# Four adjacency layers on one core: attention's diagonals move to GpSimd, its weights and inputs for what follows are loaded earlier, and the node GRU's tail is reordered

**Trace summary.** How to read it: one execution, slowest core, us unless ns; L and a number is a source line. 1 busy time by engine, 2 the same in 40 slices (tenths; PEclk the granted TensorE clock), 3 DMA queues, 4 the chain that set the end, 5 groups by cost and what they waited for, 6 DMA issues and landing times. The chain is left out here.

```text
span 2627.6 us, 51804 instructions
## 1 busy us (share of the span) xinstructions
PE 2455.5 (93%) x21389; PEld 2238.0 (85%) x21389; DVE 1609.9 (61%) x2394; ACT 1203.2 (46%) x1373; POOL 741.8 (28%) x920
## 2 busy tenths in 40 slices
PE   4889989999699999999999997879999999999999
PEld 3789969998399999999999997479999994447999
DVE  5884333335799999999999993734445550003433
ACT  4664140002678888888888883445443210000000
POOL 1553000003456656656656630640000000000000
PEclk8899989999899999999999998989999999999999
DMA  9594656677433443443343331357878877887885
GB/s 371 218 343 180 251 230 257 255 259 281 164 139 132 164 159 131 154 169 130 142 181 131 134 128 42 131 206 244 274 253 286 304 295 293 312 300 283 301 305 186
DMA packets 115237, 572.74 MB, mean 218 GB/s; under 512 B 9856, under 2 KB 68768, under 8 KB 84768
## 3 DMA queue, kind: packets, MB, share of 16 engines
q1 hardware_dynamic: 110496, 568.81, 59.3%
q10 hardware_dynamic: 4608, 2.10, 0.3%
HBM read 535.08 MB, written 35.80 MB: 217 GB/s over the span
## 5 line engine op out<-in xcount | busy, mean ns | idle before, releaser
L1247 PE MATMUL banks<-hW,region 128*128 128x128 f32 x6144 | 770.3, 279 | 0.0
L1247 PEld LDWEIGHTS banks<-hW,region 128*128 128x128 f32 x6144 | 717.7, 192 | 0.0
L898 POOL TENSOR_SCALAR row<-row 128x1024 f32<-128x1024 f32 x128 | 358.7, 2811 | 518.4 <-DMA row<-in_adj_dram 498.3
L1194 DVE SCALAR_TENSOR_TENSOR region<-banks,region 128x1024 f32<-128x1024 f32 x384 | 452.1, 1216 | 30.7 <-ACT banks L1287 22.1
L1287 ACT ACTIVATE banks<-banks 128x1024 f32<-128x1024 f32 x384 | 382.1, 1007 | 104.5 <-PE banks L1237 102.7
L866 DVE CUSTOM_DVE_ANT_0 region<-row,ebc 128x4096 f32<-128x4096 f32 x96 | 426.4, 4441 | 0.5 <-DMA ebc<-e_spill 0.4
L876 ACT ACTIVATE region<-region,stats 128x4096 f32<-128x4096 f32 x96 | 355.5, 3703 | 0.0
L1741 PE MATMUL banks<-xw_ones,wgt 128*128 128x129 f32 x2048 | 253.4, 276 | 11.8 <-DVE wgt L2023 11.8
L1237 PE MATMUL banks<-mrow,prow 128*128 128x128 bf16 x3072 | 234.8, 219 | 22.3 <-DVE region L1194 20.9
L1741 PEld LDWEIGHTS banks<-xw_ones,wgt 128*128 128x128 f32 x2048 | 238.5, 191 | 17.0 <-DVE wgt L2023 15.5
L1789 PE MATMUL banks<-xw_ones,blk 128*128 128x128 f32 x2048 | 228.9, 275 | 0.0
(11 more groups left out here) (267 smaller groups left out, 2626.7 us busy)
## 6 DMA issues: line engine op xcount, KB each, us to landing
blk<-in_adjT_blk_dram SPq DMA_DIRECT2D x64, 2048.0 KB, 8.1
region<-in_adjT_blk_dram SPq DMA_DIRECT2D x58, 2048.0 KB, 8.0
row<-in_adj_dram SPq DMA_DIRECT2D x32, 2048.0 KB, 9.5
blk<-in_adj_dram SPq DMA_DIRECT2D x32, 2048.0 KB, 7.9
ebc<-in_adjT_blk_dram SPq DMA_DIRECT2D x27, 2048.0 KB, 7.9
cos_spill<-expd SPq DMA_DIRECT2D x48, 512.0 KB, 4.1
mirror<-cos_spill SPq DMA_DIRECT2D x48, 512.0 KB, 6.9
row<-in_adjT_blk_dram SPq DMA_DIRECT2D x7, 2048.0 KB, 9.2
```

The costliest lines, as they stand in the source:

```text
L898: nc.gpsimd.tensor_scalar(piece, piece, 0.0, None, ALU.is_equal).then_inc(s_mask, 1)
L1194: nc.vector.scalar_tensor_tensor(out=wgt[q % WGT][:, :], in0=ps[:, 2 * (q % BANKS):2 * (q % BANKS) + 2, :] .rearrange("p a c -> p (a c)"), ...
L1247: last = nc.tensor.matmul(ps[:, 6 + u, h * D:(h + 1) * D], wgt[q % WGT][:, k * P:(k + 1) * P], hW[:, (j * HEADS + h) * D:(j * HEADS + h + ...
```

**Timings so far.**

| what | value |
|---|---|
| time before, median of 3 runs | 2627.21 us (2626.86 to 2630.42) |
| the profiled execution: time, span | 2629.46 us, 2627.6 us |
| TensorE busy | 2455.5 us, 93% of the span |
| VectorE busy | 1609.9 us, 61% |
| ScalarE busy | 1203.2 us, 46% |
| GpSimd busy | 741.8 us, 28% |
| edge GRU with the first row scores, about | 650 to 725 us |
| attention, about | 725 to 1624 us |
| node GRU, about | 1639 to 1740 us |

**Computes.**

```python
# layer 1: signed attention with two GRU cells, H = 128, 3 heads
adj0 = adj with its diagonal set to 0
edge_output  = gru(adj0 @ h, h, edge weights)
edge_support = mean over heads of
    softmax_rows(where(adj0 > 0, e_plus[None, :], where(adj0 < 0, e_minus[None, :], -9e15))) * adj0 @ (h @ W)
node_output  = gru(edge_support, h, node weights)
out1 = diag(adj)[:, None] * edge_output + diag(adj)[:, None] * node_output
# layer 2: cosine attention
A = exp(8 * tanh(b * cos(x_i, x_j) / 8)) * adj
out2 = (A / rowsum(A)) @ x @ W.T + bias
```

**Patch.** Attention: both diagonals of blocks 2 and later are cleared on GpSimd instead of VectorE, and the factors to invert are prepared before GpSimd's third mask piece instead of after it. Edge GRU: its buffers are moved so that columns 1024 to 3071 of attention's first block can be loaded after group 2 and only the last 1024 columns after group 7. End of attention: `ebc` and `row` outlive attention; once the last row scores are made, the node GRU's weights, `x`, hidden state and edge output are loaded into them, and the support of the first 28 blocks too; only the last 4 blocks' support is loaded in the node GRU itself. The path for negative entries goes into attention's program block. Node GRU: layer 2's first three cosine chunks and first two weighted sums stand between the node GRU's last groups.

```diff
@@ shared by attention and the node GRU
+        kept = [ebc[:, i * N:(i + 1) * N] for i in range(HEADS)]
+        node_x = row[:, 0:N]
...
+        def node_loads(sp):
+            sp.dma_start(node_wih, t_in["node_WihT"]).then_inc(s_node_w, 16)
...
+            for q in range(NT // 4):
+                c = slice(q * 512, (q + 1) * 512)
+                for to, of in ((kept[1], xT_dram), (node_x, x_dram), (kept[2], edge_dram)):
+                    sp.dma_start(to[:, c], of[:, c]).then_inc(s_grp[q], 16)
@@ edge GRU
-                    rest = masked[:, FIRST + 2048:]
+                    LAST = 3 * FIRST
+                    hid = [masked[:, FIRST + i * 512:FIRST + (i + 1) * 512] for i in range(3)] + \
+                        [chunks[:, i * 512:(i + 1) * 512] for i in range(3)]
+                    rest = masked[:, LAST:]
...
+                            if q == 2:
+                                sp.dma_start(blk[0][:, FIRST:LAST], adjT[0][:, FIRST:LAST]).then_inc(s_rest[0], 16)
...
-                        sp.dma_start(blk[0][:, FIRST:], adjT[0][:, FIRST:]).then_inc(s_rest, 16)
+                        sp.dma_start(blk[0][:, LAST:], adjT[0][:, LAST:]).then_inc(s_rest[1], 16)
@@ attention, GpSimd
+                    def pool_row_diagonal(pool, t, u):
+                        pool.wait_ge(s_mask, (t + 1) * MASKS)
+                        d = row[:, u * N + t * P:u * N + (t + 1) * P]
+                        nc.gpsimd.affine_select(out=d, in_=d, compare_op=ALU.not_equal, fill=1.0, base=0, pattern=[[-1, P]],
+                                                channel_multiplier=1).then_inc(s_rzp, 1)
+                    def pool_clear_diagonal(pool, t, u):
+                        pool.wait_ge(s_at[u], (t - u) * 8 + 16)
+                        d = blk[u][:, t * P:(t + 1) * P]
+                        nc.gpsimd.affine_select(out=d, in_=d, compare_op=ALU.not_equal, fill=0.0, base=0, pattern=[[-1, P]],
+                                                channel_multiplier=1).then_inc(s_adzp, 1)
...
                         for m in range(MASKS):
+                            if m == 2 and left:
+                                thrice(pool, t + 1, 1 - u)
+                            if m == 1 and left:
+                                pool_clear_diagonal(pool, t + 1, 1 - u)
                             if m == 2 and t >= 1:
                                 add_heads(t - 1)
                             if left >= 3:
                                 pool.wait_ge(s_nm, (t + 2) * HEADS + (m + 1) // 2)
                                 row_mask(pool, t + 3, 1 - u, m)
-                            if left and m == 2:
-                                thrice(pool, t + 1, 1 - u)
+                        if left >= 3:
+                            pool_row_diagonal(pool, t + 3, 1 - u)
@@ attention, VectorE
                             weigh(t, u, q)
-                            if q == 0 and left >= 2:
-                                row_diagonal(dve, t + 2, u)
                             if q % NCH == NCH - 1 and left >= 2:
                                 row_scores(t + 2, u, q // NCH)
-                            if q == 4 and left:
-                                clear_diagonal(t + 1, 1 - u, (t + 1 - (1 - u)) * 8 + 16)
@@ attention, SyncE, after its last block
+                    sp.wait_ge(s_nm, HEADS * NT)
+                    node_loads(sp)
+                    sp.wait_ge(s_eout, 16 * (NT - 4))
+                    node_support(sp, range(NT // 4 - 1))
                     for u in range(2):
                         store(NT - 2 + u, u)
-                    sp.wait_ge(s_eout, 16 * NT)
@@ node GRU, SyncE
-                        for q in range(GROUPS):
-                            c = slice(q * 512, (q + 1) * 512)
-                            for to, kept in ((es, sup_dram), (hidT, xT_dram), (x, x_dram), (edgeT, edge_dram)):
-                                sp.dma_start(to[:, c], kept[:, c]).then_inc(s_grp[q], 16)
...
+                        sp.wait_ge(s_last_es, 64)
+                        node_support(sp, [GROUPS - 1])
@@ node GRU's tail, TensorE (ScalarE and VectorE are reordered to match)
-                        turn_back(GROUPS - 1)
                         weight_unit(GROUPS - LAG - 1)
...
+                        cosines(0)
+                        cosines(1)
+                        turn_back(GROUPS - 1)
+                        pe.wait_ge(s_ones, 1)
                         for q in range(GROUPS - LAG, GROUPS):
                             turn_unit(q)
                             weight_unit(q)
-                            if q >= GROUPS - 2:
-                                cosines(q - GROUPS + 2)
+                            if q == GROUPS - LAG:
+                                weighted_sum(0)
+                                cosines(2)
+                            if q == GROUPS - 2:
+                                weighted_sum(1)
```

More of the change, by code:

```diff
@@ L176, in build, with node_support @@
         UC = 2 * HEADS * PARTS
+        ebc = sb("ebc", [P, HEADS * N])
+        row = sb("row", [P, 2 * N])
+        kept = [ebc[:, i * N:(i + 1) * N] for i in range(HEADS)]
+        node_x = row[:, 0:N]
+        node_small = row[:, N:2 * N]
+        node_wih, node_whh = node_small[:, 0:384], node_small[:, 384:768]
+        node_braw, node_bias = node_small[:, 768:774], node_small[:, 776:780]
+        s_grp = [nc.alloc_semaphore(name=f"node_in{q}") for q in range(NT // 4)]
+        s_node_w, s_last_es = nc.alloc_semaphore(name="node_weights_in"), nc.alloc_semaphore(name="gat_es_last_out")
+        def node_loads(sp):
+            sp.dma_start(node_wih, t_in["node_WihT"]).then_inc(s_node_w, 16)
+            sp.dma_start(node_whh, t_in["node_WhhT"]).then_inc(s_node_w, 16)
+            sp.dma_start(node_braw, t_in["node_b"].rearrange("a (k p) -> p (a k)", p=P),
+                         allow_slow_non_contiguous=True).then_inc(s_node_w, 16)
+            for q in range(NT // 4):
+                c = slice(q * 512, (q + 1) * 512)
+                for to, of in ((kept[1], xT_dram), (node_x, x_dram), (kept[2], edge_dram)):
+                    sp.dma_start(to[:, c], of[:, c]).then_inc(s_grp[q], 16)
+        def node_support(sp, groups):
+            for q in groups:
+                c = slice(q * 512, (q + 1) * 512)
+                sp.dma_start(kept[0][:, c], sup_dram[:, c]).then_inc(s_grp[q], 16)
         c1 = ExitStack()
         hW = sb("hW", [P, NT * HEADS * D], c=c1)
-        ebc = sb("ebc", [P, HEADS * N], c=c1)
-        row = sb("row", [P, 2 * N], c=c1)
         prow = sb("prow", [P, N], BF16, c=c1)
@@ L807, in build @@
                     s_hid = [sem(f"edge_hidden_in{i}") for i in range(3)]
-                    s_rest = sem("gat_blk0_rest_in")
+                    s_rest = [sem(f"gat_blk0_rest_in{i}") for i in range(2)]
                     count = moments[:, 0:LEVELS]
@@ L860, in row_ready @@
                         if h == 0:
-                            dve.wait_ge(s_rz, t + 1)
+                            if isinstance(t, int) and t < 2:
+                                dve.wait_ge(s_rz, t + 1)
+                            else:
+                                dve.wait_ge(s_rzp, t - 1)
                         wait_from(dve, s_den, t * HEADS + h + 1 - SLOTS)
@@ L1163, in store @@
                         sp.wait_ge(s_es, t + 1)
-                        sp.dma_start(sup_dram[:, bass.ts(t, P)], es[:, :]).then_inc(s_eout, 16)
+                        late = isinstance(t, int) and t >= NT - 4
+                        sp.dma_start(sup_dram[:, bass.ts(t, P)], es[:, :]).then_inc(s_last_es if late else s_eout, 16)
                     def load(t, u, left):
@@ L1189, in weigh @@
                         c = q % NCH
-                        if q == 0:
-                            dve.wait_ge(s_adz, t + 1)
+                        if q == 0 and isinstance(t, int) and t == 0:
+                            dve.wait_ge(s_adz, 1)
+                        elif q == 0:
+                            dve.wait_ge(s_adzp, t)
                         dve.wait_ge(s_r, t * Q + q + 1)
@@ L1277, in scale_sum @@
                         if h == HEADS - 1:
-                            wait_from(act, s_eout, t * 16)
+                            if isinstance(t, int) and t > NT - 4:
+                                act.wait_ge(s_last_es, (t - (NT - 4)) * 16)
+                            else:
+                                wait_from(act, s_eout, t * 16)
                         nc.scalar.activation(es_parts[h], ps[:, 6 + u, h * D:(h + 1) * D], ACT.Copy,
@@ L1325, in attend_gpsimd, with signed_path @@
                     add_heads(NT - 1)
[L1330 to L1365, removed]
+            def signed_path():
                 blk, score, wgt = masked, x, ring_last
@@ L1375, in build, with each_tile @@
                 PER = 2 + 13 * HEADS - 1
-                def each_tile(eng, body, after=None):
+                def each_tile(eng, body, after=None, before=None):
```

(158 more changed lines are left out.)

165 lines of the change are left out of this document (32 added, 133 removed).

**Effect.** Change in run time: -1.6%.

The changed kernel took 2585.43 us (median of 4 runs) against 2627.85 us, a ratio of 0.9836 (95% interval 0.9821 to 0.9851): 42.4 us less. The profiled executions, with spans of 2583.4 and 2627.6 us, differ by 44.2 us.

A forecast was written before the change was run, and what follows sets the result against it. VectorE was taken to bind attention by about 1 us a block, then TensorE; gains of 24 us in attention, 12 at the handover, 5 at attention's start and 6 in the tail sum to 47 us: 2580 us, between 2566 and 2599.

The forecast's parts named there:

- Attention: Attention's blocks: VectorE falls to about 27.0 us, TensorE becomes the limit; 0.8 us a block gained, 24 us over 30 blocks.
- TensorE's floor: Attention: TensorE needs 27.5 us a block, taken from the end, where VectorE makes no row scores.
- the share of its parts: Attention, VectorE's relief a block: 0.67 and 0.28 us for the two diagonals, 0.55 us of waiting for GpSimd's factors.
- GpSimd's room: Attention: GpSimd has 98 us free in 250, 11 us a block, enough for two selects over 128 columns.
- the prediction's other way: Attention: selects of some 7 us overfill GpSimd's 11 us, a block lasts 31.5 us, about 2694 us; slower given 0.03.
- Handover: Attention to node GRU: with inputs there, only last add, one program block change and first transposes remain; 12 us less.
- Attention's start: Attention's first block no longer waits 6.4 us for its columns, but the last quarter still comes late; 5 us gained.
- The node GRU's tail: Node GRU's tail: three cosine chunks, two weighted sums and the exponentials move into TensorE's half-idle time; 6 us gained.
- a loss in the later last transpose of the GRU's output: Node GRU's tail: the later turn_back(7) may take away part of the 6 us gained there.

**Why the prediction came out as it did.**

The time of 2585.4 us lies in the range of 2566 to 2599 us, 5 us above the forecast of 2580 us, which summed 47 us of gain from four places. The profiled runs show 44.2 us, 43.1 of them in the same four places, with other sizes: two terms were too large by 3.7 us each, two too small by 1.6 and 1.9 us, so part of the closeness is luck. The main cause is that VectorE no longer sets the pace in attention, where a block lasts 27.6 us instead of 28.5 us.

- **Attention, 24 us forecast, 20.3 us measured: the main cause.** The prediction said that VectorE binds a block of attention at 28.5 us, that TensorE's floor lies near 27.5 us, and that the change takes VectorE below it, by moving two diagonals to GpSimd and by having GpSimd prepare the factors that VectorE inverts earlier. This holds. After the change TensorE has no gap (250.00 of 250 us) and a block lasts 27.6 us. That this is a floor was shown by leaving half of the row scores out: VectorE then had 60 of 250 us free and the kernel took 2586.3 us, no less. With the diagonals and the late factors both put back, 22.5 of the 42.4 us were lost again. The term came out 3.7 us too large because not all of the 30 blocks before took 28.5 us: from 760 to 1000 us the kernel before ran 2487 TensorE instructions in 240 us, 28.1 us a block of 291, and its last blocks already ran at the floor. Its window (length, then busy time and count of TensorE's products, its weight loads, VectorE, ScalarE and GpSimd):

```profile
760.00:1000.00 240.00, 237.28 (x2487) 234.46 (x2487) 234.43 (x178) 204.88 (x187) 149.49 (x127) 1.00 0.39 145
```

- **The step that failed is the share of its parts.** The prediction put 0.95 us a block on the diagonals and 0.55 us on the wait for GpSimd's factors. In the kernel's time the runs turned that round. With the diagonals alone back on VectorE the kernel took 2588.8 us, 3.4 us more: VectorE then needs 27.76 us a block, hardly above the floor, and the diagonals cost it about 0.7 us. With the factors alone prepared late again it took 2597.2 us, 11.8 us more. A wait that lasts 0.2 to 0.6 us in most blocks lasted 3.1 us in two of 28, when VectorE's row score began just ahead of a GpSimd mask piece and held it up (6.93 us instead of 2.78 us); TensorE then stood still for 2.5 us. Some half of the 11.8 us hang on these two blocks, and such waits were seen only with the diagonals on GpSimd (0.6 us at most with both parts put back); in the other blocks the late factors cost about 0.2 us each. Put differently, from attention as it was, the early factors alone gain 22.5 - 3.4 = 19.1 us, the moved diagonals alone 22.5 - 11.8 = 10.7 us, and both together 22.5 us and not 29.8 us, as it must be above a floor.
- **Why that wait can grow.** The Trainium skill's page "SBUF — State Buffer", section "Who interferes with whom", says that a VectorE instruction with two SBUF inputs contends with a GpSimd instruction that reads SBUF, and its section "SBUF: two separate sides" that whichever starts first keeps the shared ports for its whole length. The trace agrees where VectorE comes first: the row score has two SBUF inputs, and the piece behind it took 4.15 us longer. It differs where GpSimd comes first: a row score that began 0.43 us into a mask piece of 2.78 us took 4.89 us against 4.42 us, so it lost 0.47 us and did not wait for the 2.35 us that were left; none of the changed kernel's 96 row scores took more than 5.27 us. Here the measurement decides.
- **GpSimd's room** of 11 us a block was enough. The selects took 0.44 us and 2.5 us on average, the latter nearly all waiting behind a row score, far from the 7 us each with which the prediction's other way, a slower kernel, reckoned.
- **Handover, 12 us forecast, 13.6 us measured.** From attention's last sum to the first gate product it went from 20.6 us to 7.0 us. With the inputs loaded in the node GRU's own block again the kernel took 2596.3 us, and that stretch 16.2 us: 9.2 us come from the early loads. The other 4.4 us went mostly with the separate program block, at whose barrier SyncE had waited 3.9 us; the wait for the last store changed little (1.3 us before, 0.7 us now).
- **Attention's start, 5 us forecast, 6.9 us measured.** The wait of 6.4 us for the first block's columns became one of 0.95 us: the last quarter came almost in time, where the prediction had kept more of the wait. The rest fits TensorE's clock: before, after a stop of 5.46 us, the granted clock was 0.58 of 2.4 GHz on average from 722 to 727 us, so partly at its lower level of 1.2 GHz, and one group of 16 sums took 3.73 us; now it is 1.00 from 713 to 724 us and a group takes 2.00 us.
- **The node GRU's tail, 6 us forecast, 2.3 us measured.** This term was mis-sized by more than half. The prediction counted TensorE's idle time in the tail as room; but the steady state of layer 2 still begins behind GpSimd's last roots. From them to the third weighted sum it takes 13.0 us (1691.73 to 1704.74), against 16.7 us before (1731.99 to 1748.68), 3.7 us gained: after the last roots there still come the last transposes, the last weights, the fourth cosine chunk and its tanh, which ScalarE runs ahead of the third exponential. And GpSimd's last two chains start 9.5 us apart instead of 8.1 us, since VectorE's two early products run beside GpSimd there. With the old tail alone put back, that distance was 8.2 us; the stretch took 2.6 us longer, while the kernel's 2586.4 us are not clear of the noise. The prediction looked for a loss in the later last transpose of the GRU's output; it came through GpSimd instead.

The sizes of the start and of the handover's last 4.4 us are read from the two traces; no run undid the first block's loads or set up the separate program block again, so these two are read and not shown by an experiment.

**What to carry to other kernels.**

When two engines are both near full, find the floor of the second in a stretch where the first has little to do: of the 1.5 us a block taken from VectorE only 0.9 us could count. Then look at waits of the full engine for a half-idle one before moving its work: here preparing 128x3 numbers one mask piece earlier gained 19.1 us by itself, moving two diagonals 10.7 us. And work hoisted into an idle stretch is worth what it takes off the chain that ends that stretch, not the idle time it fills.

**What the runs showed of the hardware.**

- GpSimd operations that started while VectorE made a row score, which has two inputs in SBUF, were done only after it: a select of 128x128 took 0.29 us beside the weighing, whose other input is TensorE's result, and 2.65 us behind a row score, three factors a partition (128x3) 0.26 us and 2.57 us on average. These small ones ended just after the score; a mask piece of 2.78 us ended 2.63 us after it. Which came first decided: the score 0.13 us ahead cost the piece 4.15 us, the piece 0.43 us ahead ran its usual 2.78 us.
- The other way round VectorE loses little: 0.47 us for a row score that began inside a mask piece, and 0.80 us instead of 0.29 us for a cleared diagonal in the kernel before, which began 0.38 us into such a piece.
- With the factors late, TensorE twice stopped for 2.5 us in attention. After one stop its granted clock was 0.66 on average over 5 us, so partly at 1.2 GHz, and 16 sums took 3.51 us instead of 2.00 us; after the other it stayed at 1.00.
